# The shared experts of a fused transformer stack: four blocks behind the page loop instead of two ahead and two behind

## The chip, the cores and the metric

One core of one Trainium2 chip runs the whole program. The metric is device time in microseconds (us) of one execution; several runs are summed up by their median.

## The reference, cut to what matters

The input is 4 x 512 = 2048 tokens of 256 numbers. Six layers follow each other, each on a layer-normalised x and added back to x:

```
x = x + 0.5 * ffn0(norm(x))     # 32 experts, top 4            phase 0
x = x + attention(norm(x))      # linear attention, 16 heads   phase 1
x = x + 0.5 * ffn0(norm(x))     #                              phase 2
x = x + 0.5 * ffn1(norm(x))     # 8 experts, top 2, + shared   phase 3
x = x + s4(norm(x))             # causal convolution, 4 lags   phase 4
x = x + 0.5 * ffn1(norm(x))     #                              phase 5
```

The second kind of expert layer has a shared part, which every token goes through and which depends on nothing but norm(x):

```
scores = sigmoid(xf @ gate_w.T);  topk_w, topk_idx = top_k(scores, 2)    # weights normalised, times 2.5
shared_out = silu(xf @ shared_wg.T) * (xf @ shared_wu.T) @ shared_wd.T   # inner size 352
routed_out = (topk_w[..., None] * picked).sum(axis=1)                    # 8 experts of inner size 176
return shared_out + routed_out
```

## The kernel before, in words

The tokens are cut in 4 blocks of 512, each of 4 tiles of 128. x stays on the chip in `x`. Each engine has a program of its own, written out by hand in the order in which it is to work, and semaphores join them; nothing is reordered at run time. An engine that waits holds up all that is written behind the wait.

An expert phase `ph` goes through these steps.

1. For each block b: `normalise` (VectorE: statistics of x), `rsqrt` (GpSimd: 1/sqrt), `scale_block` (ScalarE: the normalised rows, `xn`), `turn_block` (TensorE: transposes, in two halves), `turned_block` and `turned_lo` (ScalarE and VectorE: the high and the low f16 half of the transposed rows), `logits`, `choose`, `ranks`, `first_keys` (the routing). Sync writes the rows of `xn` to `rows_dram`.
2. `place` and `slot_map`: which token goes to which page of 128 rows. Then `page_loop`: GpSimd gathers the rows of a page by an indirect DMA (`gather_rows`), TensorE multiplies them with the weights of the page's expert, and Sync stores the results to `ytab_dram`. Phase 2 has 96 pages, phase 3 has 39.
3. `combine(ph, b)` on VectorE adds the results of block b to x. GpSimd fetches them first by `gather_results`, one indirect DMA for each tile and each of the top experts: 16 gathers for a block of phase 2, 8 for a block of phase 3. Both kinds of gather land in `ring`, which has 10 slots; a gather waits until the one 10 before it has been used. The last `combine` of a block lets the next phase's `normalise` start on that block.

Step 3 of a phase and step 1 of the next are interleaved, block by block. GpSimd's order around the change is the same before and after: the results of block 0 of phase 2 and 6 of block 1, `rsqrt(3, 0)`, 10 results of block 1 and 6 of block 2, `rsqrt(3, 1)`, and so on to `rsqrt(3, 3)`; then `gather_rows(3)`, `s4_diagonals`, then

```
gather_results(3, 0, 0, 8)
gather_results(3, 1, 0, 2)
rsqrt(4, 0)
gather_results(3, 1, 2, 8)
gather_results(3, 2, 0, 2)
rsqrt(4, 1)
gather_results(3, 2, 2, 8)
```

`shared_block(ph, b)` computes the shared experts of block b, in 3 chunks of 128 inner rows. TensorE runs 12 matmuls of 512 columns for gate and up and, one chunk later, 12 of 256 columns for down; ScalarE does silu (L959) and the f16 high half (L964); VectorE does the product (L1356), the low half (L1360) and, at the end, adds the sum to x (`add_y`, L1340). Its VectorE part takes a function `between(j)` which is called ahead of each of four steps: that is how the adding of results (L1331) and a `normalise` (L1109 to L1115) are put inside a shared block.

Before the change, `SHARED_BEFORE = {3: 2, ...}` puts the shared blocks 0 and 1 of phase 3 in step 1, each right behind the ranks of its block; their `between` adds the results of phase 2 for the next block. The shared blocks 2 and 3 stand behind the page loop; block 3's `between` adds the routed results of blocks 0 and 1 and normalises them for phase 4. `sh_added` counts the shared blocks that have been added to x.

Of the kernel before, what the change touches and what calls it, by code (L numbers as in the profile page):

```python
# [16 lines left out]
NBLK = 4  # L17
# [80 lines left out]
def build(nc, x_in, w0_in, late_in, small_in, cst_in, half_in, bias_in, ow_in, pick_in, ident_in, mask_in,  # L98
          rows, ytab, out):
    ctx = ExitStack()  # L100
    with ctx:
# [6 lines left out]
        def sem(name):  # L108
            return ctx.enter_context(nc.semaphore(name))
# [201 lines left out]
        sh_added = sem("sh_added")  # L311
# [85 lines left out]
            return sum(1 for j in range(i) if LN_ORDER[j][0] in FFN and j % 2 == par)  # L397


        SHARED_BEFORE = {3: 2, 5: 5}  # L400
        WEIGH_AT = (22, 4)
        LOOP_SPLITS = (range(HEADW, NEARLY), range(NEARLY, NSPLIT), (), ())

# [19 lines left out]
        def _(pe):  # L423
# [13 lines left out]
            def turn_block(ph, b, after=None):  # L437

                i = LN[ph, b]
                for h in range(2):  # L440
                    pe.wait_ge(xn_done, TPB * i + 2 * h + 2)
                    if h == 0 and after is not None:
                        pe.wait_ge(*after)
                    elif h > 0 and is_ffn0(i):
                        pe.wait_ge(xf_done, xf_before(i) + 1)
                    elif h > 0:
                        pe.wait_ge(xT_lo_done, xlo_before(i) + 1)
                    for t in range(2):
                        for hc in range(HC):
                            o = hc * 2 * P + t * P  # L450
                            last = pe.transpose(xt_ps[0][:, o:o + P], xn[:, i % 2, 2 * h + t, hc * P:(hc + 1) * P],  # L451
                                                ident[:, :])
                    last.then_inc(xT_ps, 1)
# [73 lines left out]
            def page_loop(ph):  # L527
# [59 lines left out]
                def go_down(u):  # L587
# [16 lines left out]
                        last = pe.matmul(o, hh, wl, start=False, stop=kind == 0 or i == 1)  # L604
                    last.then_inc(yu_ps, 1)

                if kind == 1:
                    pe.wait_ge(sh_added, SHARED_BEFORE[ph])
                    pe.wait_ge(w_lo_done, NSPLIT)
                pe.wait_ge(pack_done, f + 1)  # L610
                turn_rows(0)
# [10 lines left out]
            def shared_block(ph, b):  # L622
# [5 lines left out]

                looped = f + 1 if 4 * (f - 2) + b >= SHARED_BEFORE[ph] else f
                pe.wait_ge(y_act, evac_units(looped, 0, 0))  # L630
# [181 lines left out]
                    shared_block(3, b)  # L812
            hand_out(3)
            page_loop(3)
            for b in range(SHARED_BEFORE[3], NBLK):
                shared_block(3, b)

            turn_block(4, 0)
            s4_block(0)
            turn_block(4, 1, turned(4, 0))  # L820
            s4_block(1)
# [17 lines left out]
        def _(a):  # L839
# [226 lines left out]
                    shared_block(3, b)  # L1066
            token_pages(3)
            page_loop(3)
            for b in range(SHARED_BEFORE[3], NBLK):
                shared_block(3, b)  # L1070

            scale_block(4, 0)
            turned_block(4, 0)
            scale_block(4, 1)
            turned_block(4, 1)
            scale_block(5, 0)
# [19 lines left out]
        def _(v):  # L1096
# [219 lines left out]
            def combine(ph, b, first=0, end=None):  # L1316

                f, kind = FFN[ph], KIND[ph]
                k = TOPK[kind]
                end = TPB * k if end is None else end  # L1320
                if ph == 3:
                    v.wait_ge(sh_added, b + 1 if b < SHARED_BEFORE[3] else SHARED_BEFORE[3])
                for n in range(first, end):
                    j, t = n // TPB, n % TPB
                    m = b * TPB * k + n
                    g = gathers_before(f, True) + m
                    v.wait_ge(landed[g % RING], 16 * (g // RING + 1))
                    if j > 0:
                        v.wait_ge(y_added, results_before(f) + m - TPB + 1)
                    xs = x[:, b * TPB + t, :]  # L1330
                    v.scalar_tensor_tensor(xs, ring[:, g % RING, :], wk[:, b * TPB + t, j:j + 1], xs,  # L1331
                                           ALU.mult, ALU.add).then_inc(y_added, 1)
                if end == TPB * k:
                    v.wait_ge(y_added, results_before(f) + (b + 1) * TPB * k)
                    v.sem_inc(x_done[ph], 1)
# [149 lines left out]
            b = NBLK - 1  # L1485
# [13 lines left out]
            combine(2, 0)  # L1499
            normalise(3, 0)  # L1500
            for b in range(NBLK):

                def next_block(j):
                    if j > 0:
                        combine(2, b + 1, 8 + 2 * j, 10 + 2 * j)
                    if j == 3:
                        normalise(3, b + 1)

                more = b < NBLK - 1
                if more:  # L1510
                    combine(2, b + 1, 0, 6)
                turned_lo(3, b)
                choose(3, b)
                if more:
                    combine(2, b + 1, 6, 10)
                else:
                    count_pages(3)
                first_keys(3, b)
                if b < SHARED_BEFORE[3]:
                    shared_block(3, b, next_block)  # L1520
                elif more:
                    combine(2, b + 1, 10, 16)
                    normalise(3, b + 1)
            place(3)
            page_loop(3)

            def first_blocks(j):
                combine(3, j // 2, 4 * (j % 2), 4 * (j % 2) + 4)
                if j % 2 == 1:
                    normalise(4, j // 2)  # L1530

            shared_block(3, 2)
            shared_block(3, 3, first_blocks)
            turned_lo(4, 0)
            v.wait_ge(sh_added, NBLK)
            combine(3, 2)
            turned_lo(4, 1)
            add_s4(0)
# [387 lines left out]
```

## Time and profile before

| | us |
|---|---|
| median of 3 runs | 1179.28 |
| lowest and highest | 1177.14, 1185.07 |
| the profiled execution | 1178.26 |
| its span, first to last instruction | 1176.4 |

The profiled execution spends 1.86 us outside its span. Over the span TensorE's matmuls are busy 66%, VectorE 57%, GpSimd 45% and ScalarE 39%. Phase 3 lies in the middle: its first step runs from about 649 to 755 us, the page loop from there to 856, and what follows up to the routing of phase 5 to about 992.

In a timeline a row is an instruction, or some equal ones in a row (x4), with its start, its time, and in brackets how long its engine sat idle before it and what ended that. `work`, `w_hi`, `w_lo` and `late_hi` are names of memory that is used for several things: L1356 with output `w_hi` is the product of a shared block.

### The profile page before, as it was taken

Reading aid. Unit: us, or ns where it says so; the run is one execution under the profiler, and the core shown is the slowest. Engines: PE = TensorE matmul, PEld = TensorE weight load, DVE = VectorE, ACT = ScalarE, POOL = GpSimd, SP = SyncE. Lnnn points to the kernel's source line nnn. Section 1 sums busy time; section 2 is a strip of 40 time slices with the busy share of each in tenths; the row PEclk is TensorE's granted clock in tenths of the full one; section 3 lists DMA queues with packets and bytes.
Section 4 is the critical chain, followed back from the end, with each engine's and each line's share of the span. In section 5 each row is a group of like instructions: output and inputs, shape, how many; then the busy total and the mean of one; then the engine's idle time right before and its main releaser. Section 6 shows DMA issues by size and latency. Waiting matters only on the chain.

```text
span 1176.4 us, 18957 instructions
## 1 busy us (share of the span) xinstructions
PE 778.9 (66%) x5716; PEld 538.7 (46%) x5716; DVE 666.6 (57%) x1926; ACT 461.4 (39%) x1034; POOL 527.5 (45%) x622
## 2 busy tenths in 40 slices
PE   4437888751778863898871453499975445899746
PEld 3326766530445541776650232266633342566423
DVE  3595877444666437776743456665545545555344
ACT  4445754321444313764440233344422423344311
POOL 2737775417661001777515754254445301432171
PEclk9999999975889955999996686599997665999979
DMA  6515975923230000786763332143212201243141
GB/s 194 160 56 170 310 242 160 141 85 100 84 89 28 19 18 19 234 260 184 149 129 94 116 95 66 44 137 108 67 59 72 63 19 40 82 108 95 64 138 59
DMA packets 78013, 128.13 MB, mean 109 GB/s; under 512 B 11552, under 2 KB 55008, under 8 KB 77920
## 3 DMA queue, kind: packets, MB, share of 16 engines
q0 software_dynamic: 22176, 60.58, 21.3%
q1 hardware_dynamic: 55744, 66.34, 17.0%
q8 instruction: 54, 0.88, 0.3%
q14 instruction: 39, 0.32, 0.1%
HBM read 81.00 MB, written 45.88 MB: 108 GB/s over the span
## 4 chain that ended last, share of the span: by engine, by line
PE 45%; DVE 22%; DMA 9%; issue 9%; ACT 7%; POOL 7%; DVEq 0%; SPq 0%; POOLq 0%; ACTq 0%
POOL ring L1679 6%; PE gu_ps L571 6%; DMA ytab_dram<-work 6%; PE gu_ps L573 4%; PE gu_ps L572 4%; PE xt_ps L544 3%; PE xt_ps L451 3%; PE h_ps L583 3%; DVE work L1199 3%; PE y_ps L602 2%; PE y_ps L604 2%; PE y_ps L603 2%; ACT xn L849 2%; PE gu_ps L425 2%; DMA ring<-rows_dram,x_idx 2%
## 5 line engine op out<-in xcount | busy, mean ns | idle before, releaser
L1679 POOL DMA_INDIRECT ring<-rows_dram,x_idx x270 | 265.2, 982 | 267.6 <-PE xt_ps L544 113.9
L1679 POOL DMA_INDIRECT ring<-ytab_dram,y_idx x192 | 187.1, 975 | 172.3 <-DMA ytab_dram<-work 110.8
L451 PE MATMUL xt_ps<-ident,xn 128*128 128x128 f32 x192 | 45.4, 382 | 156.4 <-ACT xn L849 101.6
L1271 DVE TENSOR_TENSOR work<-xt_ps,work 128x512 f16<-128x512 f32 (+1 forms) x174 | 99.0, 570 | 41.8 <-ACT work L909 41.1
L1331 DVE SCALAR_TENSOR_TENSOR x<-ring,wk,x 128x256 f32<-128x256 f32 x192 | 84.2, 480 | 59.1 <-DMA ring<-ytab_dram,y_idx 59.1
L571 PE MATMUL gu_ps<-w_hi,work 128*128 (+1 forms) x384 | 98.5, 257 | 24.8 <-DVE work L1271 20.1
L1280 DVE SCALAR_TENSOR_TENSOR work<-gu_ps,work 128x192 f32<-128x192 f32 (+1 forms) x174 | 60.7, 349 | 93.2 <-ACT work L917 71.8
L917 ACT ACTIVATE work<-gu_ps 128x192 f32<-128x192 f32 (+1 forms) x174 | 56.5, 325 | 137.9 <-PE gu_ps L573 137.6
L544 PE MATMUL xt_ps<-ident,ring 128*128 128x128 f32 x540 | 96.5, 289 | 19.2 <-DMA ring<-rows_dram,x_idx 17.7
L451 PEld LDWEIGHTS xt_ps<-ident,xn 128*128 128x128 f32 x192 | 30.9, 195 | 166.9 <-ACT xn L849 91.9
L909 ACT ACTIVATE work<-xt_ps 128x512 f16<-128x512 f32 (+1 forms) x174 | 87.2, 502 | 44.3 <-PE xt_ps L544 36.1
L1289 DVE TENSOR_TENSOR work<-h_ps,work 96x256 f16<-96x256 f32 (+1 forms) x174 | 72.6, 417 | 55.1 <-ACT work L927 54.9
L1672 POOL TENSOR_TENSOR rstd<-ve,mhalf 128x4 f32<-128x4 f32 x24 | 27.2, 1134 | 167.5 <-DVE ve L1115 167.4
L849 ACT ACTIVATE xn<-x,shift,rstd 128x256 f32<-128x256 f32 x96 | 49.5, 588 | 124.4 <-POOL shift L1674 124.4
L572 PE MATMUL gu_ps<-w_hi,work 128*128 (+1 forms) x384 | 97.5, 254 | 0.0
L573 PE MATMUL gu_ps<-w_lo,work 128*128 (+1 forms) x384 | 97.5, 254 | 0.0
L927 ACT ACTIVATE work<-h_ps 96x256 f16<-96x256 f32 (+1 forms) x174 | 65.8, 378 | 47.3 <-PE h_ps L583 47.2
L544 PEld LDWEIGHTS xt_ps<-ident,ring 128*128 128x128 f32 x540 | 65.9, 148 | 30.6 <-DMA ring<-rows_dram,x_idx 12.1
L583 PE MATMUL h_ps<-ident,work 128*96 128x128 f32 (+1 forms) x348 | 72.4, 290 | 8.2 <-DVE work L1280 5.1
L571 PEld LDWEIGHTS gu_ps<-w_hi,work 128*128 128x128 f16 x384 | 38.3, 100 | 56.6 <-issue 49.2
L425 PE MATMUL y_ps<-late_hi,w_lo 128*128 128x256 f16 x96 | 27.9, 291 | 51.7 <-DVE w_lo L1360 51.3
L602 PE MATMUL y_ps<-w_hi,work 96*128 (+1 forms) x192 | 53.5, 279 | 11.6 <-DVE work L1289 11.5
(278 smaller groups left out, 1973.4 us busy)
## 6 DMA issues: line engine op xcount, KB each, us to landing
ytab_dram<-work SPq DMA_DIRECT2D x96, 256.0 KB
work<-w_dram SPq DMA_DIRECT2D x32, 320.0 KB, 3.7
ytab_dram<-work SPq DMA_DIRECT2D x78, 128.0 KB
rows_dram<-xn SPq DMA_DIRECT2D x16, 512.0 KB, 3.2
work<-late_dram SPq DMA_DIRECT2D x16, 304.0 KB, 5.0
ring<-rows_dram,x_idx POOLq DMA_INDIRECT x270, 3.7
ring<-ytab_dram,y_idx POOLq DMA_INDIRECT x192, 2.8
x<-x_dram SPq DMA_DIRECT2D x4, 512.0 KB, 7.2
```

Source lines behind the costliest of these rows:

```text
L451: last = pe.transpose(xt_ps[0][:, o:o + P], xn[:, i % 2, 2 * h + t, hc * P:(hc + 1) * P], ident[:, :])
L544: last = pe.transpose(xt_ps[u % 2][:, o:o + P], ring[:, g % RING, hc * P:(hc + 1) * P], ident[:, :])
L571: pe.matmul(o, xh, wh, start=hc == 0, stop=False)
L572: pe.matmul(o, xl, wh, start=False, stop=False)
L573: last = pe.matmul(o, xh, wl, start=False, stop=hc == HC - 1)
L583: last = pe.transpose(h_ps[0:pw, i * P:(i + 1) * P], prod_t[:, u % 2, i * pw:(i + 1) * pw], ident[:, :])
L602: pe.matmul(o, hh, wh, start=first, stop=False)
L849: a.activation(xn[:, par, t, :], x[:, b * TPB + t, :], ACT.Identity, bias=shift[:, par, t:t + 1], scale=rstd[:, par, t:t + 1]).then_inc(xn ...
L909: a.activation(xu_hi_t[:, u % 2, 0:n * HID], xt_ps[u % 2][:, 0:n * HID], ACT.Copy).then_inc(xu_hi, 1)
L1271: v.tensor_tensor(xu_lo_t[:, u % 2, 0:n * HID], xt_ps[u % 2][:, 0:n * HID], xu_hi_t[:, u % 2, 0:n * HID], ALU.subtract).then_inc(xu_lo, 1)
L1331: v.scalar_tensor_tensor(xs, ring[:, g % RING, :], wk[:, b * TPB + t, j:j + 1], xs, ALU.mult, ALU.add).then_inc(y_added, 1)
L1679: pool.indirect_dma_start(ring[:, n % RING, :], None, table, bass.IndirectOffsetOnAxis(idx, 0)).then_inc(landed[n % RING], 16)
```

## The change

`SHARED_BEFORE[3]` becomes 0, so that no shared block is left ahead of the page loop. All four follow it. On TensorE and ScalarE blocks 0, 1 and 2 come first, then the turning (and scaling) of block 0 for phase 4, then shared block 3. On VectorE the shared blocks 0 and 1 run with nothing between, block 2 with the adding of the routed results of block 0 (two for each of four steps) and its `normalise` in the fourth step, and block 3 with the same for block 1. The wait on `sh_added` ahead of a block's `combine` becomes one for that block's own shared sum, and TensorE's wait on it ahead of the page loop is left for phase 5 alone.

```diff
--- before.py
+++ after.py
@@ -397,7 +397,7 @@
             return sum(1 for j in range(i) if LN_ORDER[j][0] in FFN and j % 2 == par)
 
 
-        SHARED_BEFORE = {3: 2, 5: 5}
+        SHARED_BEFORE = {3: 0, 5: 5}
         WEIGH_AT = (22, 4)
         LOOP_SPLITS = (range(HEADW, NEARLY), range(NEARLY, NSPLIT), (), ())
 
@@ -604,8 +604,9 @@
                         last = pe.matmul(o, hh, wl, start=False, stop=kind == 0 or i == 1)
                     last.then_inc(yu_ps, 1)
 
+                if ph == 5:
+                    pe.wait_ge(sh_added, SHARED_BEFORE[ph])
                 if kind == 1:
-                    pe.wait_ge(sh_added, SHARED_BEFORE[ph])
                     pe.wait_ge(w_lo_done, NSPLIT)
                 pe.wait_ge(pack_done, f + 1)
                 turn_rows(0)
@@ -812,10 +813,10 @@
                     shared_block(3, b)
             hand_out(3)
             page_loop(3)
-            for b in range(SHARED_BEFORE[3], NBLK):
+            for b in range(3):
                 shared_block(3, b)
-
             turn_block(4, 0)
+            shared_block(3, 3)
             s4_block(0)
             turn_block(4, 1, turned(4, 0))
             s4_block(1)
@@ -1066,11 +1067,11 @@
                     shared_block(3, b)
             token_pages(3)
             page_loop(3)
-            for b in range(SHARED_BEFORE[3], NBLK):
+            for b in range(3):
                 shared_block(3, b)
-
             scale_block(4, 0)
             turned_block(4, 0)
+            shared_block(3, 3)
             scale_block(4, 1)
             turned_block(4, 1)
             scale_block(5, 0)
@@ -1319,7 +1320,7 @@
                 k = TOPK[kind]
                 end = TPB * k if end is None else end
                 if ph == 3:
-                    v.wait_ge(sh_added, b + 1 if b < SHARED_BEFORE[3] else SHARED_BEFORE[3])
+                    v.wait_ge(sh_added, b + 1)
                 for n in range(first, end):
                     j, t = n // TPB, n % TPB
                     m = b * TPB * k + n
@@ -1499,13 +1500,6 @@
             combine(2, 0)
             normalise(3, 0)
             for b in range(NBLK):
-
-                def next_block(j):
-                    if j > 0:
-                        combine(2, b + 1, 8 + 2 * j, 10 + 2 * j)
-                    if j == 3:
-                        normalise(3, b + 1)
-
                 more = b < NBLK - 1
                 if more:
                     combine(2, b + 1, 0, 6)
@@ -1516,23 +1510,27 @@
                 else:
                     count_pages(3)
                 first_keys(3, b)
-                if b < SHARED_BEFORE[3]:
-                    shared_block(3, b, next_block)
-                elif more:
+                if more:
                     combine(2, b + 1, 10, 16)
                     normalise(3, b + 1)
             place(3)
             page_loop(3)
 
-            def first_blocks(j):
-                combine(3, j // 2, 4 * (j % 2), 4 * (j % 2) + 4)
-                if j % 2 == 1:
-                    normalise(4, j // 2)
-
-            shared_block(3, 2)
-            shared_block(3, 3, first_blocks)
+            def first_block(j):
+                combine(3, 0, 2 * j, 2 * j + 2)
+                if j == 3:
+                    normalise(4, 0)
+
+            def second_block(j):
+                combine(3, 1, 2 * j, 2 * j + 2)
+                if j == 3:
+                    normalise(4, 1)
+
+            shared_block(3, 0)
+            shared_block(3, 1)
+            shared_block(3, 2, first_block)
             turned_lo(4, 0)
-            v.wait_ge(sh_added, NBLK)
+            shared_block(3, 3, second_block)
             combine(3, 2)
             turned_lo(4, 1)
             add_s4(0)
```

## Rows read from the trace of the kernel before

**Rows 1.** The page, part 4: the chain that ended last, by line

```profile
POOL ring L1679 6%; PE gu_ps L571 6%; DMA ytab_dram<-work 6%; PE gu_ps L573 4%; PE gu_ps L572 4%; PE xt_ps L544 3%; PE xt_ps L451 3%; PE h_ps L583 3%; DVE work L1199 3%; PE y_ps L602 2%; PE y_ps L604 2%; PE y_ps L603 2%; ACT xn L849 2%; PE gu_ps L425 2%; DMA ring<-rows_dram,x_idx 2%
```

**Rows 2.** Timeline of GpSimd ahead of the loop: start, us, instruction, idle before

```profile
645.73 0.95 POOL L1679 DMA_INDIRECT ring<-ytab_dram,y_idx  x1 [0.30 <-issue]
...
654.21 1.05 POOL L1672 TENSOR_TENSOR rstd<-ve,mhalf 128x4 f32<-128x4 f32 x1
...
655.70 1.01 POOL L1679 DMA_INDIRECT ring<-ytab_dram,y_idx  x1 [0.16 <-issue]
...
672.39 1.24 POOL L1679 DMA_INDIRECT ring<-ytab_dram,y_idx  x1 [0.30 <-issue]
...
675.19 0.95 POOL L1679 DMA_INDIRECT ring<-ytab_dram,y_idx  x1 [0.30 <-issue]
681.53 1.41 POOL L1672 TENSOR_TENSOR rstd<-ve,mhalf 128x4 f32<-128x4 f32 x1 [5.39 <-DVE ve L1115]
...
730.64 1.04 POOL L1672 TENSOR_TENSOR rstd<-ve,mhalf 128x4 f32<-128x4 f32 x1 [4.83 <-DVE ve L1115]
```

**Rows 3.** Timeline of VectorE ahead of the loop

```profile
651.05 0.16 DVE L1115 TENSOR_SCALAR ve<-mv 128x4 f32<-128x4 f32 x1
...
658.50 0.69 DVE L1123 TENSOR_TENSOR w_lo<-xt_ps,w_hi 128x512 f16<-128x512 f32 x1 [1.98 <-ACT w_hi L862]
...
668.93 0.69 DVE L1356 SCALAR_TENSOR_TENSOR w_hi<-xt_ps,w_hi 128x512 f32<-128x512 f32 x1 [2.87 <-PE xt_ps L427]
...
679.35 1.40 DVE L1109 BATCH_NORM_STATS2 bn<-x 128x6 f32<-128x256 f32 x4 [0.21 <-DVEq L1335]
...
683.61 1.29 DVE L1340 SCALAR_TENSOR_TENSOR x<-y_ps,x 128x512 f32<-128x512 f32 x2 [1.58 <-PE y_ps L427]
...
687.19 0.68 DVE L1123 TENSOR_TENSOR w_lo<-xt_ps,w_hi 128x512 f16<-128x512 f32 x1
...
698.73 0.69 DVE L1356 SCALAR_TENSOR_TENSOR w_hi<-h_ps,w_hi 128x512 f32<-128x512 f32 x1 [3.98 <-PE h_ps L427]
...
714.74 1.29 DVE L1340 SCALAR_TENSOR_TENSOR x<-y_ps,x 128x512 f32<-128x512 f32 x2 [2.83 <-PE y_ps L427]
...
718.32 0.68 DVE L1123 TENSOR_TENSOR w_lo<-xt_ps,w_hi 128x512 f16<-128x512 f32 x1
...
734.92 0.69 DVE L1123 TENSOR_TENSOR w_lo<-xt_ps,w_hi 128x512 f16<-128x512 f32 x1 [4.37 <-ACT w_hi L862]
```

**Rows 4.** Timeline of TensorE ahead of the loop

```profile
659.33 1.09 PE L451 MATMUL xt_ps<-ident,xn 128*128 128x128 f32 x4 [1.50 <-DVE w_lo L1123]
```

**Rows 5.** Timeline of TensorE behind the loop

```profile
857.11 0.39 PE L425 MATMUL gu_ps<-w_hi,late_hi 128*128 128x512 f16 x1 [0.48 <-ACT work L936]
...
872.15 0.38 PE L425 MATMUL gu_ps<-w_hi,late_hi 128*128 128x512 f16 x1
```

**Rows 6.** Timeline of VectorE behind the loop

```profile
859.98 0.69 DVE L1356 SCALAR_TENSOR_TENSOR w_hi<-xt_ps,w_hi 128x512 f32<-128x512 f32 x1 [4.31 <-PE xt_ps L427]
...
872.35 1.29 DVE L1340 SCALAR_TENSOR_TENSOR x<-y_ps,x 128x512 f32<-128x512 f32 x2 [2.10 <-PE y_ps L427]
...
891.94 1.40 DVE L1109 BATCH_NORM_STATS2 bn<-x 128x6 f32<-128x256 f32 x4 [0.21 <-DVEq L1335]
...
905.20 0.48 DVE L1331 SCALAR_TENSOR_TENSOR x<-ring,wk,x 128x256 f32<-128x256 f32 x1 [0.22 <-DMA ring<-ytab_dram,y_idx]
906.53 0.69 DVE L1123 TENSOR_TENSOR w_lo<-xt_ps,w_hi 128x512 f16<-128x512 f32 x1 [0.85 <-ACT w_hi L862]
```

**Rows 7.** Timeline of GpSimd behind the loop

```profile
894.12 1.42 POOL L1672 TENSOR_TENSOR rstd<-ve,mhalf 128x4 f32<-128x4 f32 x1 [2.13 <-DVE ve L1115]
```

**Rows 8.** Busy time by stretch, columns as named in the second line

```profile
core 0: us, PE busy (x) PEld busy (x) DVE busy (x) ACT busy (x) POOL busy (x), PEclk, DMA share, GB/s
664.70:667.30 2.60, 2.60 (x11) 0.95 (x11) 1.36 (x5) 0.00 (x0) 1.99 (x3) 0.50 0.36 101
...
742.00:756.00 14.00, 3.92 (x39) 2.29 (x35) 12.49 (x68) 5.75 (x16) 0.84 (x1) 0.50 0.00 1
```

## Prediction

> **What bounds the kernel now.** I read the chain of waits first. It is spread over many lines: no engine bounds the program, the order of hand-overs does, and the longest single entry is GpSimd's issuing of gathers [rows 1]. So the question is what sets the pace in the two stretches between which the work moves.
>
> *Ahead of the page loop* I looked at GpSimd's timeline. After the first `rsqrt` of phase 3 at 654.21 the next gather starts 1.49 us later, and 16 gathers go out up to 675.19 + 0.95 = 676.1, one each 1.30 us [rows 2]. Then GpSimd stands still for 5.39 us, until 681.53, for the statistics of block 1 [rows 2]. Those come late because they stand in the fourth step of shared block 0, at 679.35, while the last gather they need, the tenth behind the `rsqrt`, started at about 655.70 + 9 x 1.30 = 667.4 [rows 2, 3]. From `turned_lo` to `turned_lo` the blocks stand 28.7 us (658.50 to 687.19), 31.1 us (to 718.32) and, with no shared block between, 16.6 us (to 734.92) apart [rows 3]. The shared blocks therefore cost time here, but not all of theirs: a part lies in the shade of the gathers.
>
> *Behind the loop* the shared blocks are the path. TensorE starts block 2 at 857.11 and block 3 at 872.15 [rows 5], so one block with nothing between takes 15.04 us, all at full clock. In block 3 VectorE waits for gathered results in between; `normalise` of block 1 comes at 891.94, its `rsqrt` at 894.12, and the last result of block 2, fetched behind that `rsqrt`, is added at 905.20 [rows 6, 7]. The low half of block 1 of phase 4 follows at 906.53 [rows 6]. From there the routing of phase 5 hangs on it.
>
> **What the change takes away ahead of the loop.** With the shared blocks gone, block b+1's results are added as they land, and GpSimd runs without a halt: `rsqrt`, 10 gathers, 6 gathers, `rsqrt`. One such period is 1.49 + 15 steps + 0.95. With the measured 19.49 us for 15 steps it is 21.9 us, with steps of 1.25 us (0.95 and a pause of 0.30) it is 21.2 us [rows 2]; I take 21.7, nearer to the measured, since VectorE adds beside it here too. So `rsqrt(3, 2)` starts at 654.2 + 2 x 21.7 = 697.6. The last gather of block 3 is the tenth behind it and starts 1.49 + 9 x 1.27 = 12.9 us later, at 710.5. From the start of a block's last gather to the end of its statistics it took 5.5 us at block 0 (645.73 to 651.05 + 0.16) [rows 2, 3]. That gives 716.0 for `rsqrt(3, 3)`, where it now starts at 730.64 [rows 2]: **14.6 us earlier**, with 15.8 and 13.8 by the two ends. The ring of 10 slots doesn't hold it: the results that free the slots are added right behind `first_keys`, ahead of the gather that needs the slot. What follows (turning, routing, `place`, the page loop) is as before, only earlier. TensorE loses its two bursts here, but it went into the page loop at the half clock of 1.2 GHz anyway: the granted clock was 0.50 from 742 to 756 us [rows 8]. I cost that at nothing, and so the wait on `sh_added` that TensorE no longer has ahead of the loop, as the count was reached 40 us before. ScalarE no longer switches its tables between silu and exp in each block; that lies in waiting time too.
>
> **What it adds behind the loop**, in the clock of the old trace, so that the 14.6 us are still to be taken off at the end.
> - Blocks 0 and 1 with nothing between: 2 x 15.04 = 30.1 us. Block 2's gate matmuls start at 857.1 + 30.1 = 887.2.
> - Block 2 has adds and a `normalise` between. From the first product to the adding of the sum a plain block took 12.37 us (859.98 to 872.35) [rows 6] and one with such work between, block 0 ahead of the loop, 14.68 us (668.93 to 683.61) [rows 3]. TensorE reaches the first product 2.87 us after its start [rows 5, 6]. So TensorE is done at 887.2 + 2.87 + 14.68 = 904.7. The eight results of block 0 have long landed by then.
> - `normalise(4, 0)` starts 10.42 us after the first product, as at 679.35 against 668.93 [rows 3], so at 900.5, and its `rsqrt` 2.2 us later (891.94 to 894.12) [rows 6, 7], at 902.7. From an `rsqrt` to the end of the second half's transposes it took 659.33 + 1.09 - 654.21 = 6.2 us [rows 2, 4]. TensorE has this turning ahead of block 3 in its order, so block 3 starts at 908.9: a new gap of 4.2 us, in which ScalarE's `scale_block` and both low halves lie as well.
> - Block 3: the first product comes 2.87 us on at full clock, and 4.23 us on if TensorE has fallen to 1.2 GHz, as block 0 ahead of the loop did (matmuls from 664.70, product at 668.93, granted clock 0.50) [rows 3, 8]. I take 3.5, since TensorE is mostly idle in the gap before. Product at 912.4, `normalise(4, 1)` at 922.8, `rsqrt(4, 1)` at 925.0.
> - GpSimd has the last six results of block 2 behind that `rsqrt`. Before, the last add of them started 11.08 us after it (894.12 to 905.20) and ended at 11.56 [rows 6, 7]. So VectorE is free for `turned_lo(4, 1)` at 936.6, where it stands at 906.53 now: **30.1 us later**. What could be later still is the shared sum of block 3, at 912.4 + 14.7 or, as at a slow clock, + 16.0 (698.73 to 714.74) [rows 3], that is 928.4 and 1.3 us for adding it; then the first convolution block and the transposes of block 1, some 4 us: 934, under cover of the gathers.
>
> The ends of this term: 29.5 at full clock and 31.5 with the slow start and a `normalise` moved by it. I found no reason for a smaller one than 28, which needs the gap of 4.2 us to halve.
>
> GpSimd's queue is otherwise the same. The six last results of block 1 now go out behind `rsqrt(4, 0)`, from 902.7 + 1.5, and are all there by 913.5; block 3 wants the first pair of them at about 912.5 and the last at about 922: hidden. Sync's stores are not moved past anything.
>
> **Sum.** -14.6 + 30.1 = +15.5 us. Against the profiled execution's own time that is 1178.3 + 15.5 = 1193.8; that execution lies 1.0 us below the median of the runs, so I forecast **1195 us** (+1.3%). A plain way to see it: two blocks of 15 us that lay half behind gathers are put where nothing covers them. What they give back, the waits for gathers in the old block 3 (25 us long, now some 18), goes again to the gap for the turning and to the wait for block 2's results.
>
> **The port.** Gathers beside adds took 0.95 us in most rows and 1.24 us in the worst (672.39) [rows 2]. The Trainium skill states (SBUF — State Buffer, section "SBUF: two separate sides") that VectorE and GpSimd share one pair of ports, which an instruction holds to its end, and that a VectorE instruction with two SBUF inputs can be one that takes it. By that rule an unbroken run of gathers beside adds and statistics would be slower than my 1.27 us a step, which speaks against this change; the rows agree with it only in single gathers so far.
>
> **Rivals.**
> 1. *The gathers don't set the pace ahead of the loop.* Then the distances of 28.7 and 31.1 us both shrink to the 16.6 us of the last block, and the gain is 26.6 us: +3.5 us, **1183 us**, not slower by what can be told. It decides at a gather step of under (16.6 - 1.5) / 16 = 0.94 us. For it: the last block did follow in 16.6 us. Against it: its results lay ready because GpSimd had run ahead during the shared block, and no step is under 1.25 us [rows 2]. 0.07.
> 2. *Gathers stretch when nothing interrupts them*, each to the worst row: 0.29 us more on 16 + 16 + 9 gathers, 11.9 us of the gain lost: **1207 us**. This is what the port rule would do. For it the row at 672.39, against it that most beside it are at 0.95 [rows 2]. 0.05.
> 3. *Block 3 waits for results in between as now*, and takes 25 us instead of 18: +7 to 8 us, **1203 us**. It decides if block 1's results land after 922. 0.06.
> 4. *The blocks behind the loop are dearer by TensorE's clock*: all of block 3 and the stretch behind it at 1.2 GHz, +2 to 4 us: 1197 to 1199, inside my forecast's own range.
>
> **How the numbers follow.** The forecast has 0.78, with a range of its own of 1190 to 1199 (terms 13.8 to 15.8 and 28 to 31.5, and the scatter of the runs). 0.04 is left for a faster time by something not seen. The range reaches to the rivals on both sides: 1187 to 1203. A measurement of this kernel can tell some 1% from no change. Faster by over 1% (under 1167.5): 0.04. Within 1% (up to 1191): rival 1 and the low tail of the forecast, 0.13. Slower: 0.83.
>
> **What would show it.** Right: GpSimd's `rsqrt`s of phase 3 stand 21 to 22 us apart, the last at about 716, with no halt between gathers; the page loop takes as long as before; plain shared blocks behind it start 15 us apart; TensorE has a gap of about 4 us ahead of the fourth; VectorE waits for gathers ahead of `turned_lo(4, 1)`, which comes at about 936.6 - 14.6 = 922. Wrong, if the page loop starts more than 18 or less than 11 us earlier, if block 3 is over 20 us long, or if the stretch from `turned_lo(4, 1)` to the end changes its length by more than 2 us, since I have taken it as fixed.

## The result, and the profile after

| | median, us | lowest, highest | runs |
|---|---|---|---|
| before | 1178.21 | 1172.72, 1185.07 | 4 |
| changed | 1195.03 | 1190.16, 1197.28 | 4 |

The ratio is 1.0134, 95% interval [1.0071, 1.0197]: 1.3% slower. The profiled execution took 1196.11 us, 17.85 more than the one of before. The chain that ended last, by line:

```profile
POOL ring L1677 8%; PE gu_ps L571 6%; DMA ytab_dram<-work 5%; PE gu_ps L573 4%; PE gu_ps L572 4%; PE h_ps L583 3%; PE xt_ps L544 3%; PE xt_ps L451 3%; DVE work L1200 3%; PE y_ps L602 2%; PE y_ps L604 2%; PE y_ps L603 2%; PE gu_ps L425 2%; ACT xn L850 2%; PE gu_ps L427 2%
```

Line numbers have moved a little: the gather is L1677, the adding of results L1332, the product of a shared block L1357, `add_y` L1341, `turned_lo` L1124, the statistics L1110. The gathers' share of the chain has grown from 6% to 8% [rows 1].

**Ahead of the loop.** GpSimd's timeline, to hold against [rows 2]:

```profile
655.79 1.05 POOL L1670 TENSOR_TENSOR rstd<-ve,mhalf 128x4 f32<-128x4 f32 x1
...
676.27 0.95 POOL L1677 DMA_INDIRECT ring<-ytab_dram,y_idx  x1 [0.30 <-issue]
677.24 1.05 POOL L1670 TENSOR_TENSOR rstd<-ve,mhalf 128x4 f32<-128x4 f32 x1
...
698.70 1.05 POOL L1670 TENSOR_TENSOR rstd<-ve,mhalf 128x4 f32<-128x4 f32 x1
...
711.66 0.95 POOL L1677 DMA_INDIRECT ring<-ytab_dram,y_idx  x1 [0.30 <-DVE x L1332]
717.32 1.04 POOL L1670 TENSOR_TENSOR rstd<-ve,mhalf 128x4 f32<-128x4 f32 x1 [4.71 <-DVE ve L1116]
...
741.85 1.01 POOL L1677 DMA_INDIRECT ring<-rows_dram,x_idx  x1 [23.21 <-DVE x_idx L1216]
```

`rsqrt(3, 1)` follows the sixteenth gather with no pause, and `rsqrt(3, 2)` stands 21.46 us behind it: GpSimd never halts until the gathers are used up. The last `rsqrt` stands 61.5 us behind the first, where it stood 76.4 us [rows 2], and the first page gather, at 741.85, is 86.06 us behind the first `rsqrt`. TensorE has only the turning and routing left here and is granted half its clock, 1.2 GHz, all along (the column PEclk; the first two rows name the columns and give this stretch):

```profile
core 0: us, PE busy (x) PEld busy (x) DVE busy (x) ACT busy (x) POOL busy (x), PEclk, DMA share, GB/s
655.80:741.80 86.00, 18.63 (x221) 13.12 (x221) 50.35 (x215) 21.03 (x45) 45.38 (x50) 0.50 0.31 91
...
889.00:895.70 6.70, 3.96 (x21) 2.85 (x22) 3.12 (x10) 2.67 (x5) 4.88 (x6) 0.75 0.14 39
895.70:912.00 16.30, 11.08 (x65) 5.79 (x63) 9.74 (x25) 4.05 (x7) 5.21 (x6) 1.00 0.16 48
```

**Behind the loop.** TensorE starts the first shared block at 844.13. It is done with the down matmuls of block 2 just when the transposes of block 0 for phase 4 can go (892.62, with no idle time before them), and starts block 3 behind the second half of these, at 895.65:

```profile
844.13 0.39 PE L425 MATMUL gu_ps<-w_hi,late_hi 128*128 128x512 f16 x1 [0.48 <-ACT work L937]
...
892.62 1.06 PE L451 MATMUL xt_ps<-ident,xn 128*128 128x128 f32 x4
895.18 0.63 PE L451 MATMUL xt_ps<-ident,xn 128*128 128x128 f32 x4 [1.50 <-DVE w_lo L1124]
895.65 0.38 PE L425 MATMUL gu_ps<-w_hi,late_hi 128*128 128x512 f16 x1
```

VectorE's products of blocks 0, 1, 2 and 3, the statistics, the sums and the last adds, to hold against [rows 6]:

```profile
847.01 0.69 DVE L1357 SCALAR_TENSOR_TENSOR w_hi<-xt_ps,w_hi 128x512 f32<-128x512 f32 x1 [4.32 <-PE xt_ps L427]
...
861.96 0.69 DVE L1357 SCALAR_TENSOR_TENSOR w_hi<-h_ps,w_hi 128x512 f32<-128x512 f32 x1 [1.37 <-PE h_ps L427]
...
877.00 0.69 DVE L1357 SCALAR_TENSOR_TENSOR w_hi<-xt_ps,w_hi 128x512 f32<-128x512 f32 x1 [0.59 <-PE xt_ps L427]
...
887.49 1.40 DVE L1110 BATCH_NORM_STATS2 bn<-x 128x6 f32<-128x256 f32 x4 [0.21 <-DVEq L1336]
...
892.86 1.29 DVE L1341 SCALAR_TENSOR_TENSOR x<-y_ps,x 128x512 f32<-128x512 f32 x2 [2.69 <-PE y_ps L427]
...
898.52 0.69 DVE L1357 SCALAR_TENSOR_TENSOR w_hi<-h_ps,w_hi 128x512 f32<-128x512 f32 x1 [0.56 <-PE h_ps L427]
...
909.01 1.41 DVE L1110 BATCH_NORM_STATS2 bn<-x 128x6 f32<-128x256 f32 x4 [0.21 <-DVEq L1336]
...
913.28 1.29 DVE L1341 SCALAR_TENSOR_TENSOR x<-y_ps,x 128x512 f32<-128x512 f32 x2 [1.58 <-PE y_ps L427]
...
922.38 0.49 DVE L1332 SCALAR_TENSOR_TENSOR x<-ring,wk,x 128x256 f32<-128x256 f32 x1 [0.97 <-DMA ring<-ytab_dram,y_idx]
923.02 0.69 DVE L1124 TENSOR_TENSOR w_lo<-xt_ps,w_hi 128x512 f16<-128x512 f32 x1
```

and GpSimd's two `rsqrt`s with the last gather ahead of the second, to hold against [rows 7]:

```profile
889.66 1.42 POOL L1670 TENSOR_TENSOR rstd<-ve,mhalf 128x4 f32<-128x4 f32 x1 [31.18 <-DVE ve L1116]
...
900.38 0.94 POOL L1677 DMA_INDIRECT ring<-ytab_dram,y_idx  x1 [0.30 <-issue]
911.20 1.42 POOL L1670 TENSOR_TENSOR rstd<-ve,mhalf 128x4 f32<-128x4 f32 x1 [9.87 <-DVE ve L1116]
```

The plain blocks start 15 us apart (847.01, 861.96, 877.00). The sum of block 3 is added from 913.28 on, but `turned_lo(4, 1)` comes only at 923.02, right behind the add at 922.38, whose gather went out behind the `rsqrt` at 911.20. Ahead of that `rsqrt` GpSimd had stood still for 9.87 us.

Four stretches tell where the time went, each from one start to the next: **A** from `rsqrt(3, 0)` to the first page gather of phase 3, **L** (the page loop) to the first gather of its results, **T** to `turned_lo(4, 1)`, **R** to the first page gather of phase 5. The stretches are read from one profile of each kernel, the medians from all its runs. Up to A's start the changed run is 1.6 us later, and behind R 0.3 us longer; nothing was edited in either.

| us | A | L | T | R | median (ratio to before, 95%) |
|---|---|---|---|---|---|
| before | 100.9 | 103.9 | 47.5 | 86.1 | 1178.21 |
| changed | 86.1 | 104.2 | 76.9 | 87.2 | 1195.03 (1.0134 [1.0071, 1.0197]) |
| changed, once more | 85.9 | 103.9 | 77.2 | 87.0 | 1191.95 (1.0133 [1.0108, 1.0159]) |
| e1 before, blocks 0 and 1 left out | 85.8 | 104.4 | 46.2 | 85.5 | 1159.68 (0.9867 [0.9839, 0.9895]) |
| e2 changed, blocks 0 and 1 left out | 86.0 | 103.8 | 51.7 | 87.3 | 1168.50 (0.9945 [0.9923, 0.9967]) |
| e3 changed, gathers first | 86.1 | 104.2 | 71.8 | 86.1 | 1187.86 (1.0125 [1.0074, 1.0176]) |
| e3 once more | 85.9 | 104.2 | 76.7 | 85.9 | 1187.17 (1.0088 [1.0059, 1.0116]) |
| e4 before, earlier statistics | 96.3 | 104.5 | 46.9 | 86.6 | 1172.32 (0.9951 [0.9927, 0.9975]) |
| e5 changed, slower GpSimd | 98.7 | 104.3 | 77.1 | 87.3 | 1203.37, one run |
| e6 before, slower GpSimd | 107.8 | 103.8 | 47.0 | 86.6 | 1187.29, one run |
| e7 before, gathers first | 102.9 | 104.2 | 45.5 | 86.0 | 1173.21 (0.9949 [0.9932, 0.9967]) |
| e8 before, e4 and e7 together | 96.3 | 104.1 | 41.8 | 86.1 | 1165.26 (0.9884 [0.9864, 0.9903]) |
| e9 changed, turning behind block 3 | 85.9 | 104.6 | 74.8 | 86.7 | 1190.61 (1.0123 [1.0087, 1.0160]) |
| e10 e8, three blocks ahead | 103.9 | 104.9 | 39.7 | 86.0 | 1169.94 (0.9941 [0.9917, 0.9966]) |

So the change gives 14.9 us in A and takes 29.4 us in T. The kernel before has only one profile of its own, but e7 has its very code up to the page loop, and there A is 102.9 and not 100.9 us: a difference of 2 us in A can come without any edit. The first shared block, at whose start the granted clock differed, is longer by as much: from its first gate matmul to its first product it took 4.23 us in the one profile (664.70 to 668.93, granted clock 0.74 over the 5.3 us from its start) and 5.40 us in e7 (665.44 to 670.84, granted clock 0.50 up to 671), and from there to its sum 14.68 us and 15.75. Each ratio is to the kernel before on the same chip (its medians there were 1177.05 for e1 to e4, 1179.39 for e5 to e8, 1177.74 for the rest).

### The profile page after: what moved, and what is told of

Read it like the earlier page. It is cut to its first block, busy times and chain, and to the rows that moved or that the text cites. A ratio compares the mean times of both kernels' runs of the same rounds, so it can differ in the third digit from the quotient of the medians.

```text
span 1194.3 us, 18954 instructions
## 1 busy us (share of the span) xinstructions
PE 775.7 (65%) x5716; PEld 538.1 (45%) x5716; DVE 669.7 (56%) x1926; ACT 456.5 (38%) x1030; POOL 523.2 (44%) x622
## 4 chain that ended last, share of the span: by engine, by line
PE 45%; DVE 20%; DMA 9%; POOL 9%; issue 9%; ACT 7%; DVEq 0%; SPq 0%; POOLq 0%; ACTq 0%
POOL ring L1677 8%; PE gu_ps L571 6%; DMA ytab_dram<-work 5%; PE gu_ps L573 4%; PE gu_ps L572 4%; PE h_ps L583 3%; PE xt_ps L544 3%; PE xt_ps L451 3%; DVE work L1200 3%; PE y_ps L602 2%; PE y_ps L604 2%; PE y_ps L603 2%; PE gu_ps L425 2%; ACT xn L850 2%; PE gu_ps L427 2%
## 5 line engine op out<-in xcount | busy, mean ns | idle before, releaser
L1677 POOL DMA_INDIRECT ring<-rows_dram,x_idx x270 | 261.9, 970 | 272.7 <-PE xt_ps L544 119.9
L1677 POOL DMA_INDIRECT ring<-ytab_dram,y_idx x192 | 186.4, 971 | 172.3 <-DMA ytab_dram<-work 110.8
L1332 DVE SCALAR_TENSOR_TENSOR x<-ring,wk,x 128x256 f32<-128x256 f32 x192 | 85.9, 481 | 67.2 <-DMA ring<-ytab_dram,y_idx 66.8
L910 ACT ACTIVATE work<-xt_ps 128x512 f16<-128x512 f32 (+1 forms) x174 | 87.2, 502 | 44.5 <-PE xt_ps L544 36.2
L544 PEld LDWEIGHTS xt_ps<-ident,ring 128*128 128x128 f32 x540 | 65.7, 147 | 31.0 <-issue 12.3
L571 PE MATMUL gu_ps<-late_hi,work 128*128 (+1 forms) x156 | 50.2, 322 | 10.1 <-issue 8.9
```

Source lines behind the costliest of these rows:

```text
L544: last = pe.transpose(xt_ps[u % 2][:, o:o + P], ring[:, g % RING, hc * P:(hc + 1) * P], ident[:, :])
L571: pe.matmul(o, xh, wh, start=hc == 0, stop=False)
L910: a.activation(xu_hi_t[:, u % 2, 0:n * HID], xt_ps[u % 2][:, 0:n * HID], ACT.Copy).then_inc(xu_hi, 1)
L1677: pool.indirect_dma_start(ring[:, n % RING, :], None, table, bass.IndirectOffsetOnAxis(idx, 0)).then_inc(landed[n % RING], 16)
```

## The experiments

**e1 and e2: the two blocks taken out.** In both kernels the shared blocks 0 and 1 of phase 3 are left out; the counts of the semaphores follow.

```diff
 # e1, from the kernel before: blocks 2 and 3 stay behind the loop
-        SHARED_BEFORE = {3: 2, 5: 5}
+        SHARED_BEFORE = {3: 0, 5: 3}
 ...  (TensorE and ScalarE)
-            for b in range(SHARED_BEFORE[3], NBLK):
+            for b in range(2, NBLK):
                 shared_block(3, b)
 # e2, from the changed kernel (TensorE and ScalarE; on VectorE the calls for blocks 0 and 1 go)
-            for b in range(3):
-                shared_block(3, b)
+            shared_block(3, 2)
```

> The kernel before with the shared experts of blocks 0 and 1 of phase 3 left out altogether, so their part of the sum is missing. It shows what taking two shared blocks from ahead of the loop is worth, with nothing added behind. My theory (GpSimd's gathers set the pace ahead of the loop): rsqrt to rsqrt 21.5 us there, 14.9 us gained, about 1163 us. Rival (the blocks follow each other in 16.6 us once the shared work is gone): 26.6 us gained, about 1152 us.

> The changed kernel with the same two shared blocks left out, so their part of the sum is missing. My theory: the two plain blocks behind the loop are 30.0 us of pure path, but they also cover the first gathers of results; without them block 2 waits some 3.6 us for its results in between. So 26 us less than the changed kernel, about 1169 us. Rival (the cost behind the loop comes from the new order, with its turning ahead of block 3, and not from the blocks themselves): less than 20 us saved, 1175 us or more.

e1 shortened A by 15.1 us, to the very length that A has in the changed kernel, and not by the 26.6 us of rival 1. e2 shortened T by 25.3 us, and shows why not by 30: its first shared block waits for results that the two plain blocks had covered. VectorE stands 6.16 us for the first of them, the product comes at 846.23, 4.4 us behind the first gather at 841.80, where it came 0.94 us behind it (847.01 and 846.07): 3.5 of the 4.7 us that are missing. By the ratios (0.9945 against 1.0134) e2 is about 22 us faster than the changed kernel, where 26 were expected and the rival allowed less than 20; the medians can't well tell the two apart, the 25.3 us in T can.

```profile
844.59 0.48 DVE L1330 SCALAR_TENSOR_TENSOR x<-ring,wk,x 128x256 f32<-128x256 f32 x1 [6.16 <-DMA ring<-ytab_dram,y_idx]
...
846.23 0.68 DVE L1355 SCALAR_TENSOR_TENSOR w_hi<-xt_ps,w_hi 128x512 f32<-128x512 f32 x1
```

e1 and e2 compute the same, so their T compares the two orders behind the loop without the plain blocks: 51.7 against 46.2 us. Adding two results in each step of a block, with the turning ahead of block 3, is 5.5 us dearer than the old order when the results come fresh; how much of it is the granted clock, which was 0.76 in e2 from 846 to 860 us, is not shown. In the changed kernel the plain blocks hide most of that: 76.9 - 30.0 leaves 46.9 us, beside 46.2 in e1.

**e5 and e6: a slower GpSimd.** Four dependent power instructions on a spare tile, 4.30 us for the four, among the gathers of each of three blocks (the tile and `extra` itself are not shown).

```diff
-                    gather_results(2, b + 1, 6, 16)
+                    gather_results(2, b + 1, 6, 10)
+                    extra(4)
+                    gather_results(2, b + 1, 10, 16)
```

> The changed kernel with four small dependent GpSimd instructions (about 1.2 us each) put among the gathers of each of the blocks 1, 2 and 3 of phase 2's results. My theory (GpSimd's gathers set the pace ahead of the loop once the shared blocks are gone): rsqrt to rsqrt grows from 21.5 to some 26.4 us, and the stretch from the first rsqrt of phase 3 to its first page gather from 86.1 to some 100.8 us. Rival (something else sets the pace): it stays within 2 us of 86.1.

> The kernel before with the same four small GpSimd instructions for each block. My theory: the halts of GpSimd (5.4 and 7.9 us) swallow them at blocks 1 and 2, only block 3, which has no shared block beside it, pays: 101.0 us grow to some 106. Rival (the gathers set the pace there too): to 115.

In the changed kernel the distance from `rsqrt` to `rsqrt` grew from 21.46 to 25.67 us, by nearly all of the 4.30, and A by 12.7 us, three times 4.2 (my 100.8 had the four at 4.9 us). GpSimd's timeline in e5, then in e6:

```profile
649.88 1.06 POOL L1678 TENSOR_TENSOR rstd<-ve,mhalf 128x4 f32<-128x4 f32 x1
...
656.18 4.30 POOL L1671 TENSOR_TENSOR spare<-spare,mhalf 128x4 f32<-128x4 f32 x4
...
675.55 1.05 POOL L1678 TENSOR_TENSOR rstd<-ve,mhalf 128x4 f32<-128x4 f32 x1
```

```profile
656.70 1.05 POOL L1680 TENSOR_TENSOR rstd<-ve,mhalf 128x4 f32<-128x4 f32 x1
...
685.47 1.41 POOL L1680 TENSOR_TENSOR rstd<-ve,mhalf 128x4 f32<-128x4 f32 x1 [2.96 <-DVE ve L1117]
...
716.37 1.41 POOL L1680 TENSOR_TENSOR rstd<-ve,mhalf 128x4 f32<-128x4 f32 x1 [4.22 <-DVE ve L1117]
```

The distances of e6 are best held against e7, which has the same code here without the extra instructions, and whose first shared block began at the same low clock (5.40 us to its first product in both):

```profile
683.61 1.41 POOL L1672 TENSOR_TENSOR rstd<-ve,mhalf 128x4 f32<-128x4 f32 x1 [6.65 <-DVE ve L1115]
...
714.38 1.41 POOL L1672 TENSOR_TENSOR rstd<-ve,mhalf 128x4 f32<-128x4 f32 x1 [8.78 <-DVE ve L1115]
```

The first two distances are 28.77 and 30.90 us in e6 and 28.67 and 30.77 in e7: GpSimd's halts, 2.96 and 4.22 us beside 6.65 and 8.78, have swallowed the four instructions. The third distance, which has no shared block, grew by 4.7 us (18.93 to 23.63), and A by 4.9. So GpSimd sets the pace with the shared blocks gone, and does not with them there. e5 and e6 are one run each, but these distances are far apart.

**e4: is it the place of the statistics?** On GpSimd's timeline the halts ahead of `rsqrt(3, 1)` and `rsqrt(3, 2)`, 5.39 and 7.88 us, are nearly all that the shared blocks cost ahead of the loop (13.3 of 15.1 us). The question is what makes the statistics late. The prediction said: their place in the fourth step of a shared block.

```diff
-                    if j > 0:
-                        combine(2, b + 1, 8 + 2 * j, 10 + 2 * j)
-                    if j == 3:
+                    if j == 1:
+                        combine(2, b + 1, 10, 12)
+                    if j == 2:
+                        combine(2, b + 1, 12, 16)
                         normalise(3, b + 1)
```

> The kernel before with normalise(3, b+1) and the last adds in the third step of a shared block and not in the fourth. Theory of the prediction (GpSimd's halt for the late statistics is what the shared blocks ahead of the loop cost): the halts of 5.4 and 7.9 us shrink to nearly nothing, some 11 us gained, 1167 us. Rival (TensorE gets to the next turning only when it is done with the shared block, and VectorE's low half only behind the adding of the sum): the halts shrink just as much and the time falls by 0 to 2 us, 1176 to 1178 us.

A fell by 4.7 us, or by 6.6 against e7's 102.9, whose first shared block began at the same low clock as e4's; the median fell by 4.7. That is neither the 11 of the theory nor the 0 to 2 of the rival. GpSimd's halts shrank from 5.39 to 1.91 us and from 7.88 to 4.36 (before, then e4):

```profile
711.40 1.41 POOL L1672 TENSOR_TENSOR rstd<-ve,mhalf 128x4 f32<-128x4 f32 x1 [7.88 <-DVE ve L1115]
```

```profile
652.97 1.05 POOL L1673 TENSOR_TENSOR rstd<-ve,mhalf 128x4 f32<-128x4 f32 x1
...
676.89 1.04 POOL L1673 TENSOR_TENSOR rstd<-ve,mhalf 128x4 f32<-128x4 f32 x1 [1.91 <-DVE ve L1115]
...
704.31 1.04 POOL L1673 TENSOR_TENSOR rstd<-ve,mhalf 128x4 f32<-128x4 f32 x1 [4.36 <-DVE ve L1115]
```

So the place in the fourth step made up about half of the halts, not all. With the statistics in the third step TensorE takes up the next turning with no idle time before it, straight from the shared block:

```profile
681.13 0.60 PE L451 MATMUL xt_ps<-ident,xn 128*128 128x128 f32 x4
```

The shared block itself got shorter: from the first product to the sum 12.5 us (668.86 to 681.34) where it had been 14.7 [rows 3], and in the next one 12.4 (696.41 to 708.84) where it had been 16.0, since the statistics no longer hold up the last low half. What the shared blocks still cost, 96.3 against 85.8 us without them, no run takes apart: halts of 6.3 us are left, and that TensorE's and VectorE's order is behind them is argued from the row above, not shown. No run moved the statistics further up.

**e3: what comes last behind block 3.**

```diff
-            rsqrt(4, 1)
             gather_results(3, 2, 2, 8)
+            rsqrt(4, 1)
```

> The changed kernel with GpSimd's gathers of block 2's last six results put ahead of rsqrt(4, 1) and not behind it. My theory (turned_lo(4, 1) stands and waits for those gathers): GpSimd has a pause of 9.9 us before that rsqrt, the gathers fit in it, turned_lo(4, 1) comes 5 us earlier and the time falls by 5 us, to about 1190 us. Rival (the transposes of block 1 or the first convolution are what comes last there): less than 1 us.

> The changed kernel with block 2's last gathers ahead of rsqrt(4, 1), once more, on the chip of the run above: 5 us (0.4%) under the changed kernel.

GpSimd fetches in its pause, the `rsqrt` is not later (65.1 us behind the first gather of results in both), and all eight adds of block 2 follow each other without a wait; `turned_lo(4, 1)` starts 4.6 us behind the start of the sum, where it was 9.7 us (GpSimd, then VectorE):

```profile
902.64 1.15 POOL L1677 DMA_INDIRECT ring<-ytab_dram,y_idx  x1 [0.30 <-issue]
905.76 1.42 POOL L1670 TENSOR_TENSOR rstd<-ve,mhalf 128x4 f32<-128x4 f32 x1 [1.97 <-DVE ve L1116]
```

```profile
907.85 1.29 DVE L1341 SCALAR_TENSOR_TENSOR x<-y_ps,x 128x512 f32<-128x512 f32 x2 [1.58 <-PE y_ps L427]
909.05 3.25 DVE L1332 SCALAR_TENSOR_TENSOR x<-ring,wk,x 128x256 f32<-128x256 f32 x8
912.44 0.69 DVE L1124 TENSOR_TENSOR w_lo<-xt_ps,w_hi 128x512 f16<-128x512 f32 x1
```

T fell by 5.1 us in this run. The ratio didn't tell at first (1.0125 against 1.0134, with wide intervals); side by side on one chip the median is 1187.17 against 1191.95 us, and the slowest of the six runs of e3 (1190.22) is below the fastest of the changed kernel (1191.34). In that second profile T was 76.7 us, though `turned_lo(4, 1)` followed the sum nearly as closely (5.3 us). Up to the turning ahead of block 3 its times, counted from the first gather of results, are those of the first profile within 0.1 us; the first product of block 3 came 2.9 us later and the sum 4.1 us later. The row gives TensorE's granted clock at the start of block 3 as 0.60, where it was 1.00 in the first profile of e3 and in the changed kernel's (895.70 to 912, above):

```profile
892.00:898.00 6.00, 6.00 (x19) 2.19 (x17) 2.31 (x5) 1.19 (x2) 4.48 (x6) 0.60 0.35 100
```

**e9: the turning ahead of block 3.** It is put back behind it.

```diff
-            turn_block(4, 0)
             shared_block(3, 3)
+            turn_block(4, 0)
```

(and likewise on ScalarE and VectorE)

> The changed kernel with the turning, scaling and low half of block 0 for phase 4 put behind shared block 3 again, so that TensorE goes from shared block 2 straight to 3. Theory (the turning ahead of block 3 is a gap of 3 us on the path, because the last gathers of block 2 hang on rsqrt(4, 1) in block 3, and behind block 3 it lies in the shade of those gathers): the stretch from the first gather of results to turned_lo(4, 1) falls from 77.0 to 74 us. Rival (the turning then becomes what comes last behind block 3): 76 us or more.

T fell by 2.1 us, 2.4 against the second profile: most of the gap of 3.0 us, nearer to the 74 of the theory than to the 76 of the rival. Behind block 3 the turning did lie beside the gathers, whose last add is again what `turned_lo(4, 1)` follows (TensorE, then VectorE):

```profile
905.89 0.60 PE L451 MATMUL xt_ps<-ident,xn 128*128 128x128 f32 x4
```

```profile
915.46 0.48 DVE L1332 SCALAR_TENSOR_TENSOR x<-ring,wk,x 128x256 f32<-128x256 f32 x1 [1.07 <-DMA ring<-ytab_dram,y_idx]
916.09 0.69 DVE L1124 TENSOR_TENSOR w_lo<-xt_ps,w_hi 128x512 f16<-128x512 f32 x1
```

The time, 1190.61 us with a ratio of 1.0123, can't be told from the changed kernel's.

**e7 and e8: the two lessons put to the kernel before.** e7 has the gathers ahead of both `rsqrt`s; e8 adds the edit of e4.

```diff
-            rsqrt(4, 0)
             gather_results(3, 1, 2, 8)
             gather_results(3, 2, 0, 2)
-            rsqrt(4, 1)
+            rsqrt(4, 0)
             gather_results(3, 2, 2, 8)
+            rsqrt(4, 1)
```

> The kernel before with GpSimd's gathers behind the loop each ahead of the rsqrt that they now stand behind: block 1's last six and block 2's first two ahead of rsqrt(4, 0), block 2's last six ahead of rsqrt(4, 1). Theory: in shared block 3 VectorE no longer waits for block 1's results, normalise(4, 1) comes 3 us earlier and the stretch from the first gather of results to turned_lo(4, 1) falls from 47.5 to 44.5 us: 1174 us. Rival (rsqrt(4, 0) becomes late for ScalarE instead): 47.5 us or more.

> The kernel before with both edits: the earlier statistics ahead of the loop (4.7 us there in the run of that edit alone) and the gathers ahead of the rsqrts behind it (3 us by the theory). If the two add up, 7.7 us less than before, about 1169.5 us. If the time is set elsewhere, less than 5 us.

e7 shortened T by 2.0 us, e8 by 5.7, with the same edit there: in e7 TensorE's granted clock was 0.69 from 885 to 892 us, toward the end of block 3, in e8 it kept 1.00 (875 to 882). Where GpSimd had stood 8.25 us ahead of `rsqrt(4, 0)`, it now stands 2.77 us for a free slot and fetches on; both `rsqrt`s come with no pause before them (before, then e8):

```profile
879.79 1.04 POOL L1672 TENSOR_TENSOR rstd<-ve,mhalf 128x4 f32<-128x4 f32 x1 [8.25 <-DVE ve L1115]
```

```profile
867.38 0.94 POOL L1680 DMA_INDIRECT ring<-ytab_dram,y_idx  x1 [2.77 <-DVE x L1331]
...
876.73 0.94 POOL L1680 DMA_INDIRECT ring<-ytab_dram,y_idx  x1 [0.30 <-issue]
877.69 1.06 POOL L1673 TENSOR_TENSOR rstd<-ve,mhalf 128x4 f32<-128x4 f32 x1
...
887.39 1.06 POOL L1673 TENSOR_TENSOR rstd<-ve,mhalf 128x4 f32<-128x4 f32 x1
```

e8 took 1165.26 us, **1.2% under the kernel before** and, by the two ratios, 2.5% under the changed kernel (0.9884 / 1.0134). In the stretches the two edits give 4.7 and 5.7 us against the one profile of before, 10.4 together (12.3 with e7's A), and 13.7 by the ratio, where 7.7 had been expected. e7 by itself gives 6 us in the median and 2.0 in its T; its profile is the slowest of its ten runs (1178.79).

**e10: the opposite way.**

```diff
-        SHARED_BEFORE = {3: 2, 5: 5}
+        SHARED_BEFORE = {3: 3, 5: 5}
```

> The kernel before with the two edits of e8, and with shared block 2 ahead of the loop as well, so three ahead and one behind: the opposite way to the change. Theory (a block costs time only where nothing covers it; behind the loop one block lies in the shade of the first gathers of results): 7 us more ahead of the loop (103 for 96.3), 6 us less behind it (some 36 for 41.8), so within 2 us of e8, about 1.2% under before. Rival (a block costs 15 us behind and 7 ahead wherever it stands): 8 us less than e8.

It fell outside both: A is 7.6 us longer than in e8, as expected, and T only 2.1 us shorter and not 6, so 5.5 us more in all. With one block behind the loop VectorE stands 6.32 us for the first results, and again 5.60 us for TensorE later:

```profile
862.14 0.48 DVE L1331 SCALAR_TENSOR_TENSOR x<-ring,wk,x 128x256 f32<-128x256 f32 x1 [6.32 <-DMA ring<-ytab_dram,y_idx]
...
881.92 0.69 DVE L1356 SCALAR_TENSOR_TENSOR w_hi<-h_ps,w_hi 128x512 f32<-128x512 f32 x1 [5.60 <-PE h_ps L427]
```

Of the numbers tried (none, two, three ahead) two is the best, with one block behind the loop to cover the first gathers of results and one among the later ones. None ahead was tried with the gathers moved, in e3 (1.0088 and 1.0125), and one ahead wasn't tried.

## Why the prediction was right

The time and its two large terms were met, but one step was wrong, and that the median came to 1195.03 for a forecast of 1195 is luck. The forecast difference was 15.5 us; the two medians are 16.8 apart, the two profiled executions 17.85, and when the changed kernel ran once more the medians were 14.2 apart. In the profiles the two terms gave 1.0 us less than forecast (29.4 - 14.9), and what was taken as fixed gave 3.3 us more: 1.6 ahead of A, 0.3 in the loop, 1.1 in R and 0.3 behind it.

- **Ahead of the loop.** Forecast 14.6 us, measured 14.9 [rows 2 against the rows above], and 15.1 in e1; against e7's 102.9 it would be 16.8. That the gathers set the pace was argued; e5 shows it. Rival 1 (26.6 us) is refuted by e1. The period was 21.46 us, below my 21.7.
- **The reason for the old cost there** was given as the place of the statistics in the fourth step, which makes GpSimd halt. This is the step that failed: e4 moved them up, and the halts fell only from 5.39 to 1.91 and from 7.88 to 4.36 us, and A by 4.7 (6.6 against e7) of the 15.1. It didn't hurt the sum, since that went from the new period and not from the halt.
- **Behind the loop.** Forecast 30.1 us more to `turned_lo(4, 1)`; from the start of the shared work it took 78.9 us (844.13 to 923.02) and had taken 49.4 (857.11 to 906.53), so 29.5. The plain blocks were 14.95 and 15.04 us. From a block's first product to its statistics, on to the `rsqrt` and from the last `rsqrt` to the last add the intervals held within 0.1 us, and from `rsqrt(4, 0)` to the start of block 3 it took 6.0 us (889.66 to 895.65) for the 6.2 of the forecast. The one term that was mis-sized is the start of block 3: the low clock that I had allowed for didn't come, and the product followed 2.87 us on, for the 3.5 that I took. Block 2 took 15.9 us from product to sum and not 14.7, as its last down matmuls ran at a lower clock (0.75 from 889 to 895.7), so TensorE's gap ahead of block 3 was 3.0 us and not 4.2 (892.62 to 895.65). Neither bears on the sum, as block 3's start hangs on `rsqrt(4, 0)`.
- **What comes last.** The gathers behind `rsqrt(4, 1)`, as forecast; e3 shows it.
- **"As before".** The loop was 0.3 us longer in one profile and the same in the other. R was taken as fixed and was 1.1 us longer, 1.0 in the second; it was 86.1 and 85.9 in both runs of e3, where VectorE doesn't wait for the gathers. Right behind `turned_lo(4, 1)` four transposes took 1.08 us, after 7.2 us in which TensorE had waited, and 0.63 us in the kernel before; the granted clock of these 5.5 us was 0.50, and 0.80 before. That the clock explains all of it is likely and not shown.
- **Rival 2, the port.** The 42 gathers ahead of the loop took 0.94 to 1.07 us in the changed kernel, beside adds and statistics, so next to nothing was stretched. Single gathers did take longer elsewhere, 1.43 us in the old block 3 and 1.46 us in e4 (at 678.66), beside VectorE's work of a shared block. By the rule of the Trainium skill (SBUF — State Buffer, "SBUF: two separate sides") a long run of gathers beside such adds could have been slower; this trace does not show it.
- **Rival 3.** Block 1's results were never waited for in block 3: its 17.6 us (895.65 to 913.28) beside the 25 of before.

## What to carry to other kernels

Work that is moved out of the shade of a slow queue gives back only what stuck out of that shade, and costs its full length where nothing covers it: find the period that the queue would have alone, take the gain from that, and price the new place from a stretch where the same work runs bare. Then ask what each engine's fixed order makes wait for what: a fetch queued behind a small dependent step (here six gathers behind one `rsqrt`) cost 5 us of waiting, and reordering the queue took it away (e3). Last, before an engine's halt is blamed on the place of one instruction, move that instruction: here it was half of the halt.

## What the runs showed of the hardware

TensorE's granted clock differed between profiles of the same code, and with it the stretches. After the turning ahead of block 3 it was 1.00 in one run of e3 (890.2 to 896.2 us) and 0.60 in the other (892 to 898), and T differed by 4.9 us; in e7 and e8 the same edit gave 2.0 and 5.7 us; and the same code ahead of the loop gave an A of 100.9 us in before and 102.9 in e7. An edit that is worth 3 us there needs more than one profile, or a distance in which TensorE's matmuls have little part, as that from the shared sum to `turned_lo(4, 1)` (4.6 and 5.3 us in the two profiles of e3, 9.7 and 10.0 in those of the changed kernel).
